# Summing the first norm's shift and scale on TensorE as columns, tile by tile, and releasing scaled weights one tile at a time

## The edit

The products with the tiles of `wmod` move from VectorE to TensorE: for every tile, eight float32 matmuls with a block of 128x128 of the tile as weights and one column of `silc` as the moving side accumulate straight into eight columns of a PSUM bank. The steps `ms` are put between the projections. There are ten places for tiles, the last four in a buffer that is used later. The scaled weights of K, V and Q are released tile by tile. V's row is summed for both halves together. theta_Q is requested right behind W0, without a wait for theta_V and W0.

```diff
+SLOTS = 10
     for g in range(4):
-        out += [("ln", g), ("xn", g), ("x", g), ("mc", g)]
-    out += [("mc", dt) for dt in range(4, DT)] + [("colc",)]
-
-    out += [("k", 0, et) for et in range(5)] + [("ms", dt) for dt in range(DT)] + [("cols",)]
-    out += [("k", 0, et) for et in range(5, DT)]
+        out += [("ln", g), ("xn", g), ("x", g), ("mc", 2 * g), ("mc", 2 * g + 1)]
+    out += [("colc",)]
+
+    out += [("k", 0, et) for et in range(2)]
+    for dt in range(DT):
+        out += [("ms", dt)] + ([("k", 0, 2 + dt // 2)] if dt % 2 else [])
+    out += [("cols",), ("k", 0, 6), ("k", 0, 7)]
...
+        def wm_slot(n):
+            i = n % SLOTS
+            return (wmb, i * D) if i < MODS else (rowstg, (i - MODS) * D)
...
# TensorE
-                    elif kind == "colc":
-                        b = A[BANK[step, 0]]
-                        t.wait_ge(v_mod, DT)
+                    elif kind == "mc" or kind == "ms":
+
+                        dt = arg[0]
+                        n = dt if kind == "mc" else DT + dt
+                        b = U[1] if kind == "mc" else A[BANK[("ms", 0), 0]]
+                        if n == 0:
+                            t.wait_ge(a_c, 1)
+                        if n == DT:
+                            free_bank(t, step)
+                        if dt == 0:
+                            t.wait_ge(g_set, 1)
+                            t.matmul(b[:, 0:DT], BX[:, 0:P], BX[:, 0:DT], start=True, stop=False)
+                        t.wait_ge(ld_wm[n % SLOTS], 16 * (n // SLOTS + 1))
+                        w, o = wm_slot(n)
+                        for i in range(DT):
+                            m = t.matmul(b[:, i:i + 1], w[:, o + i * P:o + (i + 1) * P], silc[:, dt:dt + 1],
+                                         start=False, stop=(dt == i == DT - 1))
+                        m.then_inc(p_mod, 1)
...
                         for dt in range(DT):
                             o = dt * 512 + lo
+                            if step == ("k", 0, 0):
+                                t.wait_ge(S["v_thK"], dt + 1)
+                            elif step == ("q", NPRE // 4, 0):
+                                t.wait_ge(S["v_thQ"], dt + 1)
...
                         for dt in (2 * i, 2 * i + 1):
+                            if s == cc == 0:
+                                t.wait_ge(S["v_thV"], dt + 1)
...
# VectorE: the steps mc and ms
-                        if dt == 0:
-                            v.tensor_scalar_mul(a_[:, :], w, silc[:, 0:1]).then_inc(v_mod, 1)
-                        else:
-                            v.wait_ge(v_mod, n)
-                            v.scalar_tensor_tensor(a_[:, :], w, silc[:, dt:dt + 1], a_[:, :],
-                                                   op0=ALU.mult, op1=ALU.add).then_inc(v_mod, 1)
...
                         for dt in range(DT):
-                            m = v.tensor_scalar_mul(thK[:, dt * D:(dt + 1) * D], thKr[:, dt * D:(dt + 1) * D],
-                                                    cac[:, dt:dt + 1])
-                        m.then_inc(S["v_thK"], 1)
+                            v.tensor_scalar_mul(thK[:, dt * D:(dt + 1) * D], thKr[:, dt * D:(dt + 1) * D],
+                                                cac[:, dt:dt + 1]).then_inc(S["v_thK"], 1)
...
# GpSimd
-                g.wait_ge(v_mod, DT + 3)
+                g.wait_ge(p_mod, DT + 4)
                 w_cast(g, thV, d_thV, ld_thV)
                 for i in range(2):
                     g.dma_start(WT[:, 4 * i * D:4 * (i + 1) * D],
                                 ap(d_w0T, 4 * i * P * D, [[D, P], [P * D, 4], [1, D]])).then_inc(ld_w0, 16)
-                g.wait_ge(ld_thV, 16)
-                g.wait_ge(ld_w0, 32)
                 w_cast(g, thQ, d_thQ, ld_Qrw)
```

More of the change, by code:

```diff
@@ L224, in signals @@
         "bc": ["p_bc", "v_bc"], "vrow": ["p_vr", "p_vr", "a_vr", "a_vr", "v_thV"], "qcol": ["p_qc", "v_qc"], "qs": ["v_thQ"],
-        "colc": ["p_col", "v_col", "v_thK"], "cols": ["p_col", "v_col", "p_kc", "v_kc"],
+        "colc": ["v_col", "v_thK"], "cols": ["v_col", "p_kc", "v_kc"],
     }.get(kind, [])
@@ L253, in place_banks @@
             uses = [[(s, AT[s, step]) for s in FREED_BY[kind]]]
-        elif kind == "colc":
-            uses = [[("v_col", 1)]]
+        elif step == ("ms", 0):
+            uses = [[("v_col", 2)]]
         elif kind == "cols":
-            uses = [[("v_col", 2)], [("v_kc", 1)]]
+            uses = [[("v_kc", 1)]]
         elif kind == "vrow":
@@ L330, in build_program @@
         ld_const, ld_cb0, ld_vb = (sem(n) for n in ("ld_const", "ld_cb0", "ld_vb"))
-        ld_wm = [sem(f"ld_wm{i}") for i in range(MODS)]
+        ld_wm = [sem(f"ld_wm{i}") for i in range(SLOTS)]
         ld_row = [sem("ld_row0"), sem("ld_row1")]
@@ L349, in build_program @@
         st_out = sem("st_out")
-        p_xT, p_g2, p_u2, p_y = (sem("p_" + n) for n in ("xT", "gate", "up", "y"))
+        p_xT, p_g2, p_u2, p_y, p_mod = (sem("p_" + n) for n in ("xT", "gate", "up", "y", "mod"))
         a_own, a_c, a_init, a_W0, a_xT, a_g2 = (sem("a_" + n) for n in ("own", "c", "init", "W0", "xT", "gate"))
@@ L633, in tensor_prog @@
                     kind, arg = step[0], step[1:]
[L634 to L637, removed]
+                    if step in (("kw", 0, 0), ("es", NPRE // 2)):
+                        {"kw": lambda: t.wait_ge(ld_vb, 32), "es": lambda: t.wait_ge(a_init, 2)}[kind]()
                     if kind == "x":
@@ L644, in tensor_prog @@
                         m.then_inc(S["p_x"], 1)
-                    elif kind == "colc":
-                        b = A[BANK[step, 0]]
-                        t.wait_ge(v_mod, DT)
-                        free_bank(t, step)
[L649 to L662, removed]
+                    elif kind == "mc" or kind == "ms":
[15 more added lines that the diff above has]
+                        m.then_inc(p_mod, 1)
+                    elif kind == "cols":
+                        b2 = A[BANK[step, 0]]
+                        after(t, "v_col", *step)
+                        free_bank(t, step)
                         for et in range(DT):
@@ L670, in tensor_prog @@
                         for jh in range(2):
-                            b = A[BANK[step, jh]]
                             free_bank(t, step, jh)
-                            for dt in range(DT):
-                                m = t.matmul(b[0:1, 0:512], sa_b[:, dt:dt + 1],
+                        for dt in range(DT):
+                            for jh in range(2):
+                                m = t.matmul(A[BANK[step, jh]][0:1, 0:512], sa_b[:, dt:dt + 1],
                                              thV[:, dt * D + jh * 512:dt * D + (jh + 1) * 512],
@@ L693, in tensor_prog @@
                         else:
-                            t.wait_ge(v_mod, 2 * DT * (2 if row in (2, 5) else 3))
+                            t.wait_ge(v_mod, 2 * DT * (1 if row in (2, 5) else 2))
                         free_bank(t, step)
@@ L1038, in scalar_prog @@
                         if g == 4 and not NPRE:
-                            s_.wait_ge(v_mod, 4 * DT)
+                            s_.wait_ge(v_mod, 2 * DT)
                         s_.copy(ap(hft[(g // 4) % 2], (g % 4) * P, [[DT * 512, P], [512, DT], [1, P]]),
@@ L1050, in scalar_prog @@
                     elif kind == "vrow":
+                        s_.wait_ge(S["p_vr"], DT)
                         for jh in range(2):
-                            s_.wait_ge(S["p_vr"], jh + 1)
                             s_.activation(h2m[0:1, jh * 512:(jh + 1) * 512], A[BANK[step, jh]][0:1, 0:512],
@@ L1229, in vector_prog @@
                             if dt:
-                                v.wait_ge(v_mod, 2 * n)
+                                v.wait_ge(v_mod, 2 * (n - DT))
                             for i, a_ in enumerate(mod_sums(pair)):
@@ L1238, in vector_prog @@
                     elif kind == "colc":
-                        b = A[BANK[step, 0]]
-                        after(v, "p_col", *step)
+                        b = U[1]
+                        v.wait_ge(p_mod, DT)
                         own_.then(v.tensor_scalar_add(cac[:, 0:DT], b[:, 0:DT], 1.0))
@@ L1246, in vector_prog @@
                         for dt in range(DT):
-                            m = v.tensor_scalar_mul(thK[:, dt * D:(dt + 1) * D], thKr[:, dt * D:(dt + 1) * D],
-                                                    cac[:, dt:dt + 1])
-                        m.then_inc(S["v_thK"], 1)
+                            v.tensor_scalar_mul(thK[:, dt * D:(dt + 1) * D], thKr[:, dt * D:(dt + 1) * D],
+                                                cac[:, dt:dt + 1]).then_inc(S["v_thK"], 1)
                     elif kind == "cols":
-                        b, b2 = A[BANK[step, 0]], A[BANK[step, 1]]
-                        after(v, "p_col", *step)
+                        b, b2 = A[BANK[("ms", 0), 0]], A[BANK[step, 0]]
```

(28 more changed lines are left out.)

## The program it belongs to

```python
mod = (_silu(L0_c) @ L0_wmod).reshape(L0_c.shape[0], 6, 1, -1)
sa, ca, ga, sb, cb, gb = (mod[:, 0], mod[:, 1], mod[:, 2], mod[:, 3], mod[:, 4], mod[:, 5])
...
h = _layernorm(x, axis=-1) * (1 + ca) + sa
K = jnp.einsum('bsd,ed->bse', h, theta_K)      # V and Q with theta_V and theta_Q
# step, token by token: pred = W @ k + b; g = 2/d_h * (pred - v)
#                       W -= LR * outer(g, k); b -= LR * g; out = W @ q + b
x = x + ga * out
h = _layernorm(x, axis=-1) * (1 + cb) + sb
x = x + gb * (shared_ffn(h) + top2_experts(h))
```

## Where the time went without the edit

| What | us |
|---|---|
| median of 3 runs (lowest and highest 1503.83 and 1505.7) | 1505.39 |
| profiled execution, slowest core (7, odd) | 1504.4 |
| the other odd cores (1, 3, 5) | 1498.7, 1491.7, 1494.3 |
| even cores (0, 2, 4, 6) | 1485.1, 1491.5, 1501.9, 1486.0 |
| PE busy on core 7 | 1395.0 (93%) |
| PE's share of the chain that ended last | 83% |
| core 7: last sum of the scale's tiles begins | 43.67 |
| core 7: first projection begins | 52.65 |
| core 7: first matmul on V's weights begins | 90.77 |

### Profiler output for the unedited kernel

The page is one execution under the profiler, slowest core; times in us unless marked ns, Lnnn a source line. Parts: engine busy times, 40 slices in busy tenths (PEclk is TensorE's granted clock), DMA queues, the critical chain, the costliest instruction groups (busy, mean ns, idle before and its releaser), DMA issues.

```text
span 1504.4 us, 22841 instructions; the slowest of 8 cores (1485.1 to 1504.4 us)
## 1 busy us (share of the span) xinstructions
PE 1395.0 (93%) x7825; PEld 693.7 (46%) x7825; DVE 725.1 (48%) x1264; ACT 485.4 (32%) x784; POOL 302.1 (20%) x212
## 2 busy tenths in 40 slices
PE   1678999999999999999998899999999997999998
PEld 0333444444464554554554444644444443444445
DVE  4437555747464656657546524432222221222687
ACT  2145444545455435535434321112222221211110
POOL 0018876674400001011011110000000000000230
PEclk9989999999999999999999999999999998999999
DMA  9884355531020123122455469699999999973883
GB/s 227 215 184 140 113 154 128 168 117 46 21 71 1 43 71 99 57 95 89 85 133 162 112 137 235 152 219 181 218 199 212 206 174 230 229 161 101 332 293 127
DMA packets 80936, 223.21 MB, mean 148 GB/s; under 512 B 7462, under 2 KB 7590, under 8 KB 79784
## 3 DMA queue, kind: packets, MB, share of 16 engines
q0 software_dynamic: 47440, 112.75, 38.1%
q1 hardware_dynamic: 26898, 89.67, 17.7%
q10 hardware_dynamic: 6470, 19.15, 4.4%
HBM read 241.49 MB, written 57.67 MB: 199 GB/s over the span
## 4 chain that ended last, share of the span: by engine, by line
PE 83%; DVE 7%; issue 4%; DMA 3%; ACT 1%; another core or an unknown queue 1%; POOL 0%; DVEq 0%; ACTq 0%; POOLq 0%; SPq 0%
PE prep L713 9%; PE u L974 9%; PE gate L943 7%; PE up L943 7%; PE u L872 6%; PE gate L940 5%; PE up L940 5%; PE prep L974 4%; PE up L778 4%; PE up L804 4%; PE gate L778 4%; PE gate L794 3%; PE prep L730 2%; PE gate L837 2%; DVE WT L1352 2%
## 5 line engine op out<-in xcount | busy, mean ns | idle before, releaser
L1477 DVE TENSOR_TENSOR act<-up,sgb 128x512 bf16<-128x512 f32 (+1 forms) x128 | 84.1, 658 | 291.1 <-PE up L943 185.7
L1131 ACT ACTIVATE sgb<-gate 128x512 bf16<-128x512 f32 (+1 forms) x128 | 72.9, 570 | 427.5 <-PE gate L943 217.8
L1352 DVE TENSOR_TENSOR WT<-WT,u 128x512 f32<-128x512 f32 x240 | 153.1, 678 | 39.6 <-PE u L872 38.7
L872 PE MATMUL u<-Gsb,Ktk 128*128 128x512 bf16 x480 | 126.5, 379 | 15.8 <-DVE WT L1352 15.3
L1100 ACT CAST Wbf<-WT 128x1024 bf16<-128x1024 f32 x120 | 124.8, 1041 | 4.6 <-DVE WT L1352 4.5
L1666 POOL DMA_INDIRECT hx<-h2m,sl x28 | 29.9, 1069 | 402.7 <-DVE sl L1460 397.0
L713 PE MATMUL prep<-hft,s_thK 128*128 128x512 bf16 x448 | 105.0, 379 | 1.4 <-ACT hft L1040 1.4
L1611 POOL TENSOR_SCALAR x2b<-x2b,silc 128x1024 f32<-128x1024 f32 x28 | 79.8, 2849 | 26.5 <-DMA x2b<-wmod 25.3
L794 PE MATMUL gate<-Wbf,Kft 128*128 128x512 bf16 x256 | 79.1, 383 | 0.0
L974 PE MATMUL u<-w0d,act 128*128 128x512 bf16 x328 | 75.4, 379 | 0.0
L872 PEld LDWEIGHTS u<-Gsb,Ktk 128*128 128x128 bf16 x480 | 42.2, 97 | 70.7 <-issue 38.3
(11 more groups left out here) (262 smaller groups left out, 2270.9 us busy)
## 6 DMA issues: line engine op xcount, KB each, us to landing
x2b<-wmod POOLq DMA_DIRECT2D x32, 512.0 KB, 5.3
yx<-ring SPq DMA_DIRECT2D x32, 512.0 KB, 8.0
xb<-x SPq DMA_DIRECT2D x18, 512.0 KB, 4.5
wmb<-wmod SPq DMA_DIRECT2D x16, 512.0 KB, 15.5
hx<-zero ACTq DMA_DIRECT2D x4, 2048.0 KB, 14.7
pair<-gw POOLq DMA_DIRECT2D x4, 2048.0 KB, 34.3
w1u<-uw POOLq DMA_DIRECT2D x4, 2048.0 KB, 50.2
w1d<-dw POOLq DMA_DIRECT2D x4, 2048.0 KB, 60.2
```

The costliest lines, as they stand in the source:

```text
L872: m = t.matmul(U[jh][:, 0:512], Ktk[s % 2][:, cc * D + dt * P:cc * D + (dt + 1) * P], Gsb[:, cc * D + jh * 512:cc * D + (jh + 1) * 512], s ...
L1352: v.tensor_add(w, w, U[jh][:, 0:512]).then_inc(S["v_W"], 1)
L1477: v.tensor_mul(act[k % 2][:, fj * ACW:fj * ACW + COLS[k]], R[2 + n % 2][:, 0:COLS[k]], sgb[n % 2][:, 0:COLS[k]]).then_inc(v_act, 1)
```

## Forecast, written ahead of the run

It took the kernel to be bound by TensorE almost everywhere, so changes to its chain at the start go through to the end. Terms -3.5 +13 +13 -3 gave about +19: 1524 us, range 1502 to 1536.

## Measured

Change in run time: +1.3%.

The changed kernel takes 1526.65 us (median of 4 runs, 1519.62 to 1532.31); the kernel before took 1505.55 us beside it. The ratio is 1.0129, with a 95% interval of 1.009 to 1.0169. It is not the quotient of the medians, which differ by 21 us; it stands for 19.4. Either way the change is slower, clear of the noise. Ratios and intervals leave out the executions in which the cores of one die ran at a lower clock (two of seven with wide matmuls and one of fifteen of the kernel before, further down); medians hold them.

The account below looks back on a forecast made before the run.

Parts of the forecast that it names:

- The first projection 3.5 us earlier: In the start: first projection of K at 49 in place of 52.65, 3.5 us earlier.
- may run a little behind: In the start: TensorE, taking tiles in order at 3.5 us each between transposes, may lag slightly behind their landing.
- The opposite case: Narrow passes keep the clock up, first projection at 46, earlier weight requests shorten waits: about 1501 us; faster given 0.15.
- 13 us for the shift's 128 passes at the fast clock: Amid the eight projections: 14.7 us of passes come in, 1.84 go, 13 more.
- 13 us more by the clock: Amid the projections: narrow passes let the clock fall, 13 us more with tiles low most of the time.
- slow tiles and few slow projections: Split of the clock's 13 us: tiles low most of the time, few projections slow; all projections slow would be about 10.
- That the clock is the mechanism: Narrow passes seem to drop TensorE's clock: a tile then costs 3.5 us, a projection up to 1.8 more.
- 3 us back before V: Before V's products: most of the 3.6 us wait for V's scaled weights given back, counted as -3.
- More places for tiles bring nothing by themselves: In the start: extra tile places gain nothing, since tiles queue behind one another in an already full queue.
- The slowest core is an odd one: Slowest core is not one starting with own chunks; it gains only V's wait, not the 8.9 us for Q.

## Looking back

### Why the prediction was right, and where its terms were off

The time, 1526.65 us, lies in the forecast range (1502 to 1536) and 2.7 us above the forecast value of 1524. The cause is the one named: the sum of the shift moved from VectorE, where it ran beside TensorE's work at next to no cost, into TensorE's own chain, where next to nothing was idle. There it is 128 narrow passes, matmul instructions with one moving column, sixteen for each of its eight tiles. With the shift's sum alone put back on VectorE, and all the rest of the change kept, the kernel took 1503.81 us against 1508.92 of before. That the value came within 3 us is partly luck: four executions spread over 12.7 us, and the terms were off both ways. Each term below begins with what was forecast; the figures are means of the four odd cores in the profiled executions, where no core is named.

- **The first projection 3.5 us earlier: mis-sized.** It came 0.9 us earlier (51.5 in place of 52.4). The 9.0 us between the last tile's sum and the first projection did shrink to a little over 1 us between the last pass and the first projection. But TensorE needs 3.4 us for each of eight tiles plus four transposes, 30 us without a gap from 21 to 51 us on core 3. The forecast had seen that it "may run a little behind"; it was the limit. Two things bear that out: with 32 matmuls added among the scale's passes the first projection came at 55.1 us, and on the even cores, where the first transpose begins some 7 us sooner (at 12.9 us on core 4, at 20.7 on core 3), it came at 47.3 us in place of 51.2, though TensorE waited there 2.0 us for tiles as well (core 4). The opposite case, in which the passes keep the clock up and the first projection begins at 46 us, did not come.
- **13 us for the shift's 128 passes at the fast clock: right as far as it can be seen.** 128 x 0.115 less the 1.84 us of the old closing passes is 12.9. That is worked out, not measured, since no core ran all of them fast; where they were fast, 32 took 3.71 us, 0.116 each.
- **13 us more by the clock: right in sum, wrong in its split.** The stretch from the first projection of K to the first Gram product of K grew from 23.1 to 50.0 us, 26.9, in the mean of the odd cores. Of this 12.9 are the passes, 2.3 are there with the shift on VectorE too (25.4 us in that run: the bias comes later, and the last two projections wait for a bank to be emptied; the forecast had no term for it), and the remaining 11.7 are put down to the clock, by subtraction. The forecast had slow tiles and few slow projections. On cores 1 and 3 both were slow nearly throughout: passes 0.21 us, projections 3.57. On core 5 it was the reverse of the forecast: 96 of the 128 passes ran at 0.12 us, and the projections behind them took 3.3 us, near half speed. Core 7 had some of both.
- **That the clock is the mechanism: right**, though it was a guess from one place in the trace, where eight matmuls took 3.02 us after narrow passes and sixteen 3.62 before. The granted clock at that place, on core 7 of the kernel before from 68 to 71 us, was 0.61. The runs bear it out twice more. With 32 wide matmuls added among the passes the stretch got shorter though more was computed, 43.8 us in place of 50.0, and on core 3 the clock was 1.00 in place of 0.53 in the window from 60 to 70 us. It did not stay there: from 80 to 90 us it was 0.50 again. With the passes in one row behind six projections, on core 3 the first 32 took 0.116 us each at clock 1.00 and the next 96 took 0.205 as it fell to 0.50. There the stretch is 20.8 us longer than with the shift on VectorE (46.2 against 25.4): 12.9 are the passes at the fast clock, and 96 passes at 0.205 in place of 0.115 make 8.6 more.
- **3 us back before V: right, then partly lost.** From the first Gram product to V's first matmul 14.3 us became 10.8. About 1 us was lost again before the first product with W0. In the kernel with the shift back on VectorE 3.6 us were lost there, to the transfer of W0, which on core 3 is requested 4.2 us later than before and lands at 91 us.
- **More places for tiles bring nothing by themselves: not contradicted, not shown.** The first projection follows TensorE's own passes, so that no run of this case lets the places show.
- **The slowest core is an odd one: right for the changed kernel**, in all four of its executions; of fourteen executions of the kernel before, an even core was the longest in four. The even cores reach their first product with W0 17 us later than before (99.2 to 116.1 us) and end 2.1 later, 1493.2 us in the mean against 1491.1. On core 4 two waits of TensorE account for 11.7 us of what was got back: the one for Q is gone (8.9 us) and the one for its scaled weights went from 4.2 to 1.4. What gave back the rest was not told apart. Since the odd cores end the changed kernel, none of it shows in the time.

The sum of the measured terms, -0.9 +26.9 -3.5 +1.0, is 23.5 us. That is how much later the odd cores reach the first product with W0 (96.6 to 120.1), and in the same executions they end 24.4 us later. That this goes through 1400 us of TensorE-bound work whole is likely but not shown to the microsecond: over all executions on record the odd cores end 17.9 us later (1518.0 against 1500.1), and the start was only read in one of each.

The passes' price has a plain reading. Each has one column to stream and 128 columns of float32 weights to load, and where they stand in a row the profile has weight loads busy for all of the time (10.00 of 10.00 us from 30 to 40 us on core 3): their time is that of the loads. The Trainium skill, "TensorE: Matmul & The Clock Gate", section "LDWEIGHTS (loading the stationary operand)", gives a load's time by its columns alone, their number over 1.2 in ns; for 128 columns that is an estimate of 107 ns. The trace comes near it at the high level of the clock (0.115 to 0.12 us for a pass in a row of them) and not at the low one (0.205 to 0.213), and the measurement decides.

### What to carry to other kernels

A sum that runs on an engine with time to spare, beside the busy one, cost next to nothing here; moved to the busy engine it cost its whole time. Products with one moving column were paid by their weight loads, and here they were paid twice, since the clock fell behind them for the wide matmuls as well: price such a row of passes with durations from either level, and look at the granted clock of a small window, not at the mean of the run (0.977 on core 3 here). Ask also which cores end the kernel, before a wait is shortened that only the others have.

### What the runs showed of the hardware

- On core 3 of the changed kernel TensorE was busy for 10.00 of 10.00 us and at clock 0.50 to 0.53 from 60 to 90 us, with 32 narrow float32 passes and 8 wide matmuls by turns. With 8 wide ones of 512 columns more, spread among every 32 passes, it was at 1.00 from 60 to 70 us on cores 3, 5 and 7, but at 0.67 on core 1.
- The granted clock in the windows does not tell all: from 20 to 50 us the changed kernel's rows show 1.00, and its passes took 0.213 us each there, as long as at 0.50 later. That they ran at the low level is read from the durations alone; those of like instructions are the better witness.
- Two cores that run the same program took the same stretch in 54.5 and 44.1 us (cores 3 and 5 of the changed kernel), by how the clock's two levels fell on passes and projections.
- A transfer of 1 KB (the two rows of V's part sent to `bb`) held TensorE for 1.4 to 4.2 us on all four odd cores of the kernel with wide matmuls, where no odd core waited for it before (and one, core 7, in the change: 2.8 us). On these four cores it took 5.8 to 8.7 us from issue to landing, and before 1.7 on cores 3 and 5 and up to 7.2 on cores 1 and 7, where nothing waited for it. Why it is late there was not tried.
